# Behind cross attention: residual rows by identity products, rotation and key masks in halves, the last expert in two halves

**Profiler page.** The page is one execution under the profiler, slowest core; times in us unless marked ns, Lnnn a source line. Parts: engine busy times, 40 slices in busy tenths (PEclk is TensorE's granted clock), DMA queues, the critical chain, the costliest instruction groups (busy, mean ns, idle before and its releaser), DMA issues.

```text
span 262.5 us, 3888 instructions; the slowest of 8 cores (254.9 to 262.5 us)
## 1 busy us (share of the span) xinstructions
PE 246.2 (94%) x1315; PEld 198.0 (75%) x1315; DVE 165.5 (63%) x312; ACT 157.2 (60%) x291; POOL 159.3 (61%) x158
## 2 busy tenths in 40 slices
PE   7986988999999968999999999999999988899995
PEld 6976776778878746788877887887867656589994
DVE  1357458779988767877489877999622257345231
ACT  1465685699968775775877878588662002035330
POOL 2228589929799499986999999888930044000000
PEclk9998999999999999999999999999999999599999
DMA  6965020202006700000000026029915000000000
GB/s 127 176 184 208 0 81 4 80 1 82 0 0 181 312 0 4 0 0 2 0 0 0 1 52 271 0 72 283 413 78 179 0 0 4 1 1 2 0 0 20
DMA packets 5668, 18.52 MB, mean 71 GB/s; under 512 B 1544, under 2 KB 2446, under 8 KB 4368
## 3 DMA queue, kind: packets, MB, share of 16 engines
q1 hardware_dynamic: 5216, 18.25, 22.2%
q10 hardware_dynamic: 432, 0.02, 0.1%
HBM read 18.14 MB, written 0.13 MB: 70 GB/s over the span
## 4 chain that ended last, share of the span: by engine, by line
PE 72%; DMA 8%; POOL 6%; issue 5%; DVE 4%; SPq 2%; ACT 1%; POOLq 0%; DVEq 0%
PE bank L118 49%; DMA wq<-in_wq 6%; PE late_bank L1188 4%; PE late_bank L1206 3%; PE sbank L1206 3%; DMA w<-in_w 2%; PE bank L835 1%; PE sbank L1188 1%; POOL probT L556 1%; PE late_bank L1100 1%; PE late_bank L1074 1%; PE bank L374 1%; DVE keyT L680 1%; PE bank L823 1%; SPq L184 1%
## 5 line engine op out<-in xcount | busy, mean ns | idle before, releaser
L118 PE MATMUL bank<-probT,val 128*128 128x512 f32 x312 | 80.7, 406 | 3.4 <-POOL probT L556 3.4
L118 PE MATMUL bank<-qkT,keyT 128*128 128x512 f32 x312 | 78.5, 399 | 1.8 <-DVE keyT L680 1.6
L118 PEld LDWEIGHTS bank<-probT,val 128*128 128x128 f32 x312 | 57.8, 188 | 20.0 <-POOL probT L556 5.0
L118 PEld LDWEIGHTS bank<-qkT,keyT 128*128 128x128 f32 x312 | 58.3, 190 | 15.6 <-issue 2.9
L700 DVE SCALAR_TENSOR_TENSOR running<-bank,bias,running 128x512 f32<-128x512 f32 x48 | 35.9, 748 | 17.8 <-ACT sT_low L596 11.6
L556 POOL TENSOR_TENSOR probT<-sT_high,probT 128x512 fp32r<-128x512 f32 x26 | 33.4, 1297 | 7.2 <-ACT probT L629 6.9
L556 POOL TENSOR_TENSOR probT<-sT_low,probT 128x512 fp32r<-128x512 f32 x26 | 33.5, 1295 | 3.4 <-ACT probT L629 3.1
L596 ACT ACTIVATE sT_low<-bank,bias 128x512 f32<-128x512 f32 x26 | 17.9, 688 | 18.1 <-PE bank L118 18.1
L629 ACT ACTIVATE probT<-sT_high 128x512 fp32r<-128x512 f32 x26 | 16.2, 626 | 9.2 <-PE bank L118 9.2
L596 ACT ACTIVATE sT_high<-bank,bias 128x512 f32<-128x512 f32 x26 | 17.7, 680 | 4.7 <-PE bank L118 4.6
L550 POOL TENSOR_TENSOR val<-stage,val 128x1024 fp32r<-128x1024 f32 (+1 forms) x8 | 16.1, 2009 | 6.2 <-ACT val L651 6.0
(11 more groups left out here) (185 smaller groups left out, 384.6 us busy)
## 6 DMA issues: line engine op xcount, KB each, us to landing
w<-in_w SPq DMA_DIRECT2D x8, 1024.0 KB, 7.4
stage<-in_ctx SPq DMA_DIRECT2D x6, 512.0 KB, 4.5
wq<-in_wq SPq DMA_DIRECT2D x2, 512.0 KB, 12.0
wk<-in_wkT SPq DMA_DIRECT2D x2, 512.0 KB, 13.1
wv<-in_wv SPq DMA_DIRECT2D x1, 1024.0 KB, 6.8
wout<-in_wout SPq DMA_DIRECT2D x1, 1024.0 KB, 12.2
wqk<-in_wqk SPq DMA_DIRECT2D x1, 512.0 KB, 12.9
g1b<-in_g1b SPq DMA_DIRECT2D x1, 256.0 KB, 14.6
```

The costliest lines, as they stand in the source:

```text
L118: mm = pe.matmul(out, weights(a), moving(b), start=first and n == 0, stop=last and n == 2)
```

**Timings so far.**

- time, median of 3 runs: 264.64 us (263.35 to 264.86)
- time of the profiled execution: 264.29 us
- its span on the slowest core (core 6): 262.5 us; the other cores 254.9 to 261.0 us
- mean granted TensorE clock of the cores: 0.980 on cores 2 and 6, 0.993 on the other six
- busy on core 6: PE 246.2 us (94%), DVE 165.5, ACT 157.2, POOL 159.3
- the tail on core 6: last y products from 199.51, hidden layers from 231.02, last product ends at 259.86, output DMA issued at 260.39

**Computes.**

```python
x = x + xattn(ctx_1024, layernorm(x), mask)     # cross attention, 1601 keys + 64 latents, 16 heads of 64
x = x + attn(layernorm(x))                      # causal, 64 rows, 16 heads of 16, rotary q and k
x = x + ffn(layernorm(x))                       # 4 experts of 256 -> 1024 -> 256, the best 2 of each row
# attn
q = rope(heads(x @ W_q.T + b_q)); k = rope(heads(x @ W_k.T + b_k)); v = heads(x @ W_v.T + b_v)
probs = softmax((q @ k.T + causal) / sqrt(16))
return (probs @ v) @ W_o.T + b_o
# ffn: c and c_sum are constants of the weights
h = gelu(xf @ w1 + b1); y = h @ w2 + b2; c = gelu(b1) @ w2 + b2; c_sum = c.sum(0)
out = sum over the best two of gate * (y - c + c_sum)
```

**Patch.** Both residual additions on VectorE go: the rows of `x` and of `x1` enter the PSUM sums by a product with the identity, the moments and the normalised rows are read from PSUM, and a copy of the sum for later use is taken beside them. The product of the q and k bias moves from behind the y products into their middle, where two fillers stood. The q and k product, the rotation and the transposes go in halves, q first; VectorE does all of the rotation (GpSimd did the second part), and ScalarE masks one half of the keys, VectorE the other. One causal mask moves behind the transposes of the keys, a filler takes its place. TensorE has ten fillers where it had twelve (GpSimd does a third part of the constants), put as 1, 1, 5, 3 instead of 2, 1, 1, 1, 4, 3. The two transposed activations `attT` and `xn2T` are copied in halves. The last expert's product, its addition and the output's DMA go in two halves of 128 columns.

```diff
     def _(sp):
-        sp.wait_ge(S["acc_done"], E4 + 1)
-        sp.dma_start(out, acc[:, :]).then_inc(S["out_in"], 16)
+        for n in range(KD):
+            sp.wait_ge(S["acc_done"], E4 + 1 + n)
+            sp.dma_start(out[:, n * P:(n + 1) * P], acc[:, n * P:(n + 1) * P]).then_inc(S["out_in"], 16)
...
     def _(act):
+        act.wait_ge(S["a_stat"], 1)
+        act.activation(x1[:, :], x1_bank, ACT.Copy).then_inc(S["x1_done"], 1)
...
+        act.wait_ge(S["r_full"], 3)
+        for u in range(2):
+            act.activation(kpar[:, 1, u, :], r_bank[2], ACT.Copy, scale=headmask[:, u:u + 1]).then_inc(S["kpar_done"], 1)
...
-        act.wait_ge(S["attT_full"], 1)
-        act.activation(attT[:, :, :], attT_bank.rearrange("p (k x) -> p k x", k=KD), ACT.Copy).then_inc(S["attT_done"], 1)
+        for k in range(KD):
+            act.wait_ge(S["attT_full"], k + 1)
+            act.activation(attT[:, k, :], attT_bank[k], ACT.Copy).then_inc(S["attT_done"], 1)
...
     def _(pool):
-        pool.tensor_tensor(r[:, :, 1, :], s[:, :, 0, :], c[:, :, 1, :], ALU.add).then_inc(S["rot_done"], 1)
+        pool.wait_ge(S["rot_done"], 4)
-        for t in range(2):
+        for t in range(3):
             constant_part(pool, link, W, 2, t)
...
     def _(dve):
         dve.wait_ge(S["x1_full"], 1)
-        link(dve.tensor_tensor(x1[:, :], x1_bank, x[:, :], ALU.add))
-        moments(0, x1, "a_stat")
+        moments(0, x1_bank, "a_stat")
         dve.wait_ge(S["a_rstd"], 1)
+        dve.wait_ge(S["x1_done"], 1)
+        dve.tensor_scalar(xn[:, :], x1_bank, mv[:, 0, 0:1], rstd[:, 0:1], ALU.subtract, ALU.mult).then_inc(S["xn_done"], 1)
...
+        for n in range(2):
+            half = slice(n * D, (n + 1) * D)
+            dve.wait_ge(S["qk_full"], n + 1)
+            cos, sin = (rot[:, m, :].unsqueeze(1).to_broadcast([P, 32, 8]) for m in range(2))
+            src = qk_bank[n].rearrange("p (a i) -> p a i", i=8)
+            dve.tensor_tensor(rc[:, half].rearrange("p (a i) -> p a i", i=8), src, cos, ALU.mult).then_inc(S["rcs_done"], 1)
+            dve.tensor_tensor(rs[:, half].rearrange("p (a i) -> p a i", i=8), src, sin, ALU.mult).then_inc(S["rcs_done"], 1)
+            c, s, r = (m[:, half].rearrange("p (h two i) -> p h two i", two=2, i=8) for m in (rc, rs, rqk))
+            dve.wait_ge(S["rcs_done"], 2 * n + 2)
+            dve.tensor_tensor(r[:, :, 0, :], c[:, :, 0, :], s[:, :, 1, :], ALU.subtract).then_inc(S["rot_done"], 1)
+            dve.tensor_tensor(r[:, :, 1, :], s[:, :, 0, :], c[:, :, 1, :], ALU.add).then_inc(S["rot_done"], 1)
+
+        dve.wait_ge(S["r_full"], 2)
+        dve.tensor_tensor(kpar[:, 0, :, :], r_bank[1].unsqueeze(1).to_broadcast([P, 2, P]),
+                          headmask[:, :].unsqueeze(2).to_broadcast([P, 2, P]), ALU.mult).then_inc(S["kpar_done"], 1)
...
         dve.wait_ge(S["o_full"], 1)
-        dve.tensor_tensor(x2b[:, :], o_bank, x1[:, :], ALU.add).then_inc(S["x2_done"], 1)
-        dve.wait_ge(S["x2_done"], 1)
-        moments(1, x2b, "d_stat")
+        moments(1, o_bank, "d_stat")
+        dve.tensor_copy(acc[:, :], o_bank).then_inc(S["x2_done"], 1)
         dve.wait_ge(S["d_rstd"], 1)
+        dve.tensor_scalar(xn2[:, :], o_bank, mv[:, 1, 0:1], rstd[:, 1:2], ALU.subtract, ALU.mult).then_inc(S["xn2_done"], 1)
...
     def _(pe):
             if half == 0:
-                pe.wait_ge(W["gb_done"], 1)
-                constants(2)
-
-        pe.wait_ge(ones_done, 1)
-        pe.wait_ge(c_in, CONSTANTS)
-        pe.matmul(qk_bank, ones[32:33, :], W["bqk"], start=True, stop=False)
+
+                pe.wait_ge(ones_done, 1)
+                pe.wait_ge(c_in, CONSTANTS)
+                pe.wait_ge(W["scale_done"], BLOCKS)
+                for n in range(2):
+                    pe.matmul(qk_bank[n], ones[32:33, :], W["bqk"][:, n * D:(n + 1) * D], start=True, stop=False)
+                pe.matmul(x1_bank, ident[:, :], x[:, :], start=True, stop=False)
...
-        for g in range(4):
+        for g in range(3):
             pe.matmul(bank[g][:, 0:4 * L], ident[:, :], causal[:, :], start=True, stop=False)
+        pe.wait_ge(W["gb_done"], 1)
+        constants(1)
         pe.wait_ge(S["xn_done"], 1)
...
+        for n in range(2):
+            half = slice(n * D, (n + 1) * D)
+            for k in range(KD):
+                pe.wait_ge(S["xnT_done"], k + 1)
+                mm = pe.matmul(qk_bank[n], xnT[:, k, :, :, :].rearrange("p b u l -> p (b u l)")[:, L:L + P], wqk[:, k, half],
+                               start=False, stop=k == KD - 1)
+            mm.then_inc(S["qk_full"], 1)
...
         mm.then_inc(S["v_full"], 1)
-        constants(1)
         pe.wait_ge(S["rot_done"], 2)
-        for n in range(2):
-            for k in range(2):
-                mm = pe.transpose(r_bank[n][:, k * P:(k + 1) * P], rqk[:, (2 * n + k) * P:(2 * n + k + 1) * P], ident[:, :])
-            mm.then_inc(S["r_full"], 1)
-        constants(1)
+        for k in range(2):
+            mm = pe.transpose(r_bank[0][:, k * P:(k + 1) * P], rqk[:, k * P:(k + 1) * P], ident[:, :])
+        mm.then_inc(S["r_full"], 1)
+        pe.wait_ge(S["rot_done"], 4)
+        for k in range(2):
+            if k:
+                pe.wait_ge(S["qT_done"], 1)
+            pe.transpose(r_bank[1 + k], rqk[:, (2 + k) * P:(3 + k) * P], ident[:, :]).then_inc(S["r_full"], 1)
+        pe.matmul(bank[3][:, 0:4 * L], ident[:, :], causal[:, :], start=True, stop=False)
...
-        constants(4)
+        constants(5)
...
                 pe.matmul(o_bank, ones[64:65, :], W["bo"], start=True, stop=False)
+                pe.wait_ge(S["x1_done"], 1)
+                pe.matmul(o_bank, ident[:, :], x1[:, :], start=False, stop=False)
...
         for k in range(KD):
             pe.wait_ge(S["att_done"], k + 1)
-            mm = pe.transpose(attT_bank[:, k * P:(k + 1) * P], att[:, k * P:(k + 1) * P], ident[:, :])
-        mm.then_inc(S["attT_full"], 1)
-        pe.wait_ge(S["attT_done"], 1)
+            pe.transpose(attT_bank[k], att[:, k * P:(k + 1) * P], ident[:, :]).then_inc(S["attT_full"], 1)
         for k in range(KD):
+            pe.wait_ge(S["attT_done"], k + 1)
             mm = pe.matmul(o_bank, attT[:, k, :], wos[:, k, :], start=False, stop=k == KD - 1)
...
+            for half in (slice(0, D),) if e < E4 - 1 else (slice(0, P), slice(P, D)):
+                for t in range(HT):
+                    if t % 4 == 0:
+                        pe.wait_ge(S["h_done"], 2 * e + t // 4 + 1)
+                    mm = pe.matmul((bank[2] if half.start else e_bank[e])[:, half], hid[:, e, t, :], w2[e][:, t, half], start=t == 0, stop=t == HT - 1)
+                mm.then_inc(S["e_full"], 1)
```

More of the change, by code:

```diff
@@ L423, in cross_attention @@
     total_full, total_read, total_step, total_inv, total_diag = sem("total_full"), sem("total_read"), sem("total_step"), sem("total_inv"), sem("total_diag")
-    scale_full, scale_done, scaled = sem("scale_full"), sem("scale_done"), sem("out_scaled")
+    scale_full, scale_done, scaled = sem("scale_full"), W["scale_done"], sem("out_scaled")
     val_high, pv_done = sem("val_high"), sem("pv_done")
@@ L876, in tail @@
     y = W["y"]
-    x1, xn, xn2, att, acc, x2b = (sb(n, [P, D]) for n in ("x1", "xn", "xn2", "att", "acc", "x2b"))
+    x1, xn, xn2, att, acc = (sb(n, [P, D]) for n in ("x1", "xn", "xn2", "att", "acc"))
     xnT = sb("xnT", [P, KD, B, 2, L])
@@ L894, in tail @@
     bank = [sbank[:, 512 * n:512 * n + 512] for n in range(4)] + [ps(f"late_bank{n}")[:, :] for n in range(4, 8)]
[L895 to L898, removed]
+    y_bank, x1_bank, xnT_bank = (bank[2], bank[7]), bank[5][:, 0:D], bank[5][:, D:2 * D]
+    qk_bank, v_bank, r_bank = (bank[6][:, 0:D], bank[3][:, D:2 * D]), bank[7], (bank[5][:, 0:D], bank[6][:, 0:P], bank[5][:, D:D + P])
+    p_bank, pv_bank, attT_bank, o_bank = bank[6:8], bank[5][:, 0:D], [b[:, 0:P] for b in bank[6:8]], bank[0][:, 0:D]
+    xn2T_bank, l_bank, c_bank = (bank[1][:, 0:P], bank[2][:, D:D + P]), bank[2][:, 0:E4], bank[4][:, D:2 * D]
     h_bank, e_bank = (bank[3], bank[5], bank[6], bank[7]), [bank[n][:, 0:D] for n in (4, 0, 1, 4)]
@@ L910, in _ @@
     def _(sp):
-        sp.wait_ge(S["acc_done"], E4 + 1)
-        sp.dma_start(out, acc[:, :]).then_inc(S["out_in"], 16)
-        sp.wait_ge(S["out_in"], 16)
+        for n in range(KD):
+            sp.wait_ge(S["acc_done"], E4 + 1 + n)
+            sp.dma_start(out[:, n * P:(n + 1) * P], acc[:, n * P:(n + 1) * P]).then_inc(S["out_in"], 16)
+        sp.wait_ge(S["out_in"], 16 * KD)
     @block.scalar
@@ L931, in _ @@
         act.activation(pt[:, 0:4, :], p_bank[0].rearrange("p (a x) -> p a x", a=4), ACT.Copy).then_inc(S["p_out0"], 1)
-        act.wait_ge(S["attT_full"], 1)
-        act.activation(attT[:, :, :], attT_bank.rearrange("p (k x) -> p k x", k=KD), ACT.Copy).then_inc(S["attT_done"], 1)
-        act.wait_ge(S["xn2T_full"], 1)
-        act.activation(xn2T[:, :, :], xn2T_bank.rearrange("p (k x) -> p k x", k=KD), ACT.Copy).then_inc(S["xn2T_done"], 1)
```

(69 more changed lines are left out.)

**Effect.** Faster: a run takes 1.5% less time than it did.

| | before | after |
|---|---|---|
| time, median (range) | 264.46 us (263.35 to 264.86, 4 runs) | 259.92 us (259.58 to 260.69, 4 runs) |
| profiled execution, its slowest core | 264.29 us, span 262.5 us (core 6) | 259.84 us, span 258.1 us (core 0) |
| mean granted clock of the cores | 0.980 to 0.993 | 0.987 (core 0), 0.993 (core 4), 1.000 (six cores) |

The ratio is 0.9849, 95% interval 0.9803 to 0.9896: faster by 4.0 us (2.8 to 5.2). The time lies under the forecast of 262.8 us and under its range (260.9 to 264.5).

A forecast was written before the change was run, and what follows sets the result against it. Up to 231 us the tail was taken as bound by a chain through all engines, or TensorE's list where full, then by TensorE alone. Terms summed to -1.75 us, giving 262.8 us, range 260.9 to 264.5.

The forecast's parts named there:

- the chain through the engines: Tail up to 231 us: waits link all engines, and TensorE's list is the limit where it stands full between links.
- the term for TensorE's clock: Output product and fillers behind it: 4.5 us at the lower clock, about 2.2 at the upper; open, up to 2 us either way.
- Bias product out of the chain at the output projection: Output projection: bias product (1.05 us) leaves the chain, identity product of x (about 0.55) joins the y products: -0.5 us.
- First residual addition off VectorE: Behind x1: removing 0.44 us on VectorE gains nothing, as TensorE issues three masks and an equally long filler.
- q and k, rotation and key masks in halves: Self attention: earlier first half of q and k, slower VectorE rotation, masking by two engines, second key transpose waiting: -0.7 us together.
- Fifth filler and identity product ahead of the second transposes of the probabilities: Self attention: filler and identity product of x1 put the second transposes of the probabilities behind their exponentials: +0.2 us.
- Halved copy of the transposed attention output (attT): Before the output product: halved attT lets that product start earlier, -0.4 us.
- Second addition off VectorE: Behind the output product: gains nothing, since TensorE is busy with fillers from 226.63 to 230.33 us, mostly at clock 0.50.
- Halved copy of the transposed xn2: Copy of xn2T, behind the second addition: taking it in halves was to save 0.15 us.
- the end: Last product in halves takes perhaps 0.1 us more, last addition and DMA, half as large, 0.3 less: -0.2 us.
- the way to a slower kernel: With two fillers fewer the clock falls already around 214 us, doubling transposes, scores and value products: some 2.5 us more, 265.3.

**Why the prediction was wrong.**

The measured time is 259.92 us; 262.8 us was forecast, with a range from 260.9 us. The forecast for the chain through the engines was nearly right as a sum; the term for TensorE's clock, put at zero, was mis-sized.

The chain, forecast as -1.75 us, measured as -1.5 us (63.5 to 62.0 us from a core's first y product, the start of its tail, to its end, on cores whose clock stayed up). Fillers are the products of the constant sum that stand where TensorE would wait:

- Bias product out of the chain at the output projection, -0.5 forecast: -0.43.
- First residual addition off VectorE, 0 forecast because TensorE's list of masks and fillers is the later one: 0. The transposes of the normalised rows came 0.43 us earlier, all of it from the step before, though the addition's 0.44 us on VectorE was gone.
- q and k, rotation and key masks in halves, -0.7 forecast: -0.69 (scores 1.12 us earlier, less the 0.43). The agreement is partly luck. The rotation started 0.85 us earlier, where about 1.05 was counted; its eight operations took 2.5 us, where 2.9 was counted; and from its end to the scores it took 0.13 us more than before, where a saving was counted, as the second key transpose waits for the copy of q.
- Fifth filler and identity product ahead of the second transposes of the probabilities, +0.2 forecast: +0.43. The filler cost nothing: the first transposes of the probabilities began 3.01 us behind the scores, 3.02 before. The identity product behind them (0.63 us on the chain) is what puts the second transposes later.
- Halved copy of the transposed attention output (attT), -0.4 forecast: -0.38, by the transposes of xn2. Second addition off VectorE, 0 forecast: next to nothing. From the output product to the transposes of xn2 it was 3.52 us without the addition and 3.59 with it put back, and with both products undone as well a tail was even 0.3 us shorter.
- Halved copy of the transposed xn2 -0.15 and the end -0.2 forecast: -0.18 and -0.25.

The step that failed is the clock. The prediction saw the output product and the fillers behind it at a granted clock of 0.50, priced a fall that vanishes at up to 2 us, but put it at zero in the sum, and gave a loss of clock as the way to a slower kernel: with two fillers fewer, the clock would fall sooner. Two things were misread. The fillers are fewer over the tail (ten for twelve), but between the scores and the output product, where TensorE waits for one engine after the other, the list got fuller: five fillers for four, and an identity product. And the tail's clock was read on core 6 alone. Before, it fell to the lower of its two levels (1.2 GHz) on five of eight cores, which cost 1.5 us on three of them and 2.5 us on two; the time is that of the slowest core, so one fall in eight can be enough. After, it fell on one core of eight, and on none of eight in a second execution.

That filling TensorE's waits there keeps the clock up, and that this saves time, is shown without the rest of the change. With seven products without use put into TensorE's waits between the probabilities and the output product, the kernel before had no fall on eight cores and took 0.9922 of its former time (0.9883 to 0.9962), though its chain up to the hidden layers was 0.18 us longer. That the fuller list of the change does the same is shown by counts. With the fifth filler moved back ahead of the scores and the second identity product taken out of the changed kernel, the chain was 0.3 us shorter and falls were back on four cores of eight. With these two products alone, the kernel before had two falls of eight and was not slower (0.9967, 0.9935 to 1.0), although its chain was 0.4 us longer. Over these kernels, a tail with both products had the fall on 3 of 24 cores, and one without them or other products there on 9 of 16. The mean granted clock of four cores over many executions on one chip has the same order: 0.990 in the kernel before, 0.992 in the changed kernel without the two products, 0.994 in the kernel before with them, 0.998 with the waits filled by 17 products without use. That 0.992 is over 0.990 hints that the rest of the change helps the clock a little too.

The main causes are thus a chain shorter by 1.5 us and TensorE's clock, which now stays up on nearly all cores; with the waits filled and the chain as before, that was worth about 2 us on the slowest core (0.0078 of 264.46 us is 2.1 us, measured on another chip). Their sum, 3.6 us, lies inside the measured 4.0 us (2.8 to 5.2). How the gain splits in one pair of executions depends also on luck with the start of the tail, which comes anywhere from 188 to 197 us on a core, in both kernels. In the two profiled executions the slowest core's span went from 262.5 to 258.1 us. Without any fall the latest tail would have ended at 260.7 us before and at 257.7 us after (an estimate from the starts of the tails and their 63.5 and 62.0 us). So of these 4.4 us some 1.5 are the chain, 1.5 the falls (1.8 us before, 0.3 us after) and 1.5 the earlier start of the latest tail (197.2 to 195.7 us), which the change does not explain.

What the Trainium skill says in "TensorE: Matmul & The Clock Gate", section "HAM oscillation — how this bites in real kernels", bears on this: TensorE that waits for DMA between short bursts of products goes back to half its clock and runs the next burst slowly. This case's rows agree that short bursts with waits come ahead of the lower clock, but with far shorter waits than the DMA waits of that section: the longest wait before the output product was 0.5 us, in the kernel before on core 4, whose clock then fell. The same page of the Trainium skill, section "What's actually happening", says that the number of products that one kernel runs at the lower clock at its start differs from run to run. In this case's tail the like was seen between cores: two cores with the same 3.66 us of TensorE work in the same 4.56 us went on at a mean clock of 0.67 and of 1.00.

Open is what decides on one core whether the clock falls, and how far the shorter waits of the halved copies help beside the two products (two falls of eight with the products alone, one of sixteen with the whole change).

**What to carry to other kernels.**

In a latency-bound stretch, read the granted clock on every core and not on the slowest alone: a fall comes on some cores and not on others with the same work, and the slowest core was one with a fall in three of the four kernels here that had any. A filler is worth most where TensorE waits for several short links in a row and a long run of products follows; there even a product without use can pay, if it is no longer than the wait. Count fillers by stretch and not by their sum, and keep them out of the way of the link behind them: the second identity product cost 0.43 us of chain here, while the fifth filler, inside a wait, cost none. Taking an addition off VectorE beside a full TensorE list gave nothing once and 0.07 us once.

**What the runs showed of the hardware.**

- TensorE's clock fell although no wait in that stretch was longer than 0.5 us: in the kernel before, core 4 was busy for 3.65 of 4.86 us from the transposes of the probabilities to the output product, and then ran 5.20 us at a mean clock of 0.67. Core 5, with 3.66 of 4.87 us, stayed at 1.00. With the waits filled (5.08 of 5.08 us), no core fell.
- A float32 product of 128 by 128 with 128 columns, sent back to back with its weights loaded for each pass, took 0.25 us (14 passes, seven products, in 1.73 to 1.83 us); weight loads took 0.19 us each in the trace and overlap in part.
- Halving the last product cost 0.1 us on TensorE (1.78 and 1.80 us for 3.47 us), and the addition behind it fell from 0.48 to 0.35 us; the output's DMA took 1.5 us per half (median) for 1.7 us in one piece.
